# Gated cross-attention and expert routing: the second scattered copy of the rows gets a buffer of its own

### What does this kernel compute?

```python
# x (32, 56, 256), ctx (32, 1500, 256), mask (32, 1500); 16 heads of 16; 8 experts, the best 2 of each token
hs = layernorm(x)
q, k, v = hs @ Wq.T + bq, ctx @ Wk.T + bk, ctx @ Wv.T + bv       # split into heads
scores = where(mask > 0.5, q . k / 4, -1e4), clipped to +-50
delta = rs * ((softmax(scores) . v) @ Wo.T + bo)
x = x + tanh(g_xattn) * (layernorm(delta) * ln_gamma + ln_beta)
y = layernorm(x)
probs, experts = softmax(top2(y @ w_router))
x = x + tanh(g_ffn) * sum over the two experts of probs * (relu(y @ w_fc) ** 2 @ w_proj)
```

### What was edited?

The second scatter no longer reads `y_row`. GpSimd copies the row and its second label into a new buffer `y_copy` (two copies) and scatters from there; VectorE's `relabel` is gone, and `y_rows` waits for the first scatter's landing and for GpSimd's copies, no longer for the second scatter's landing. In the last pair, the first expert tile is turned between the second and third of the last four scores, with its evacuations beside it. The two parts of the table of tiles move to other units of the last pair (8 and 9, before 9 and 10), and the routing weights of the first 14 pairs to a later step of the experts.

```diff
--- before.py
+++ after.py
@@ -154,6 +154,7 @@
         w_tok = sb("w_tok", [P, 2, NE])
         acc = sb("acc", [P, NP, D])
         y_row = sb("y_row", [P, 2, WR])
+        y_copy = sb("y_copy", [P, WR])
         zero_row = sb("zero_row", [P, WR])
         held = [sb(f"held_{i}", [P, 1]) for i in range(3)]
 
@@ -304,7 +305,7 @@
         sent = [sem(f"sent{i}") for i in range(2)]
         tab_done = sem("tab_done")
         dest_done = sem("dest_done")
-        relabelled = sem("relabelled")
+        copied = sem("copied")
         diff_done = sem("diff_done")
         e21_done = sem("e21_done")
         weights_done = sem("weights_done")
@@ -450,7 +451,8 @@
             pool.memset(zero_row[:, :], 0.0).then_inc(ones_done, 1)
             pool.memset(ones[:, :], 1.0).then_inc(ones_done, 1)
             pool.memset(y_row[:, :, :], 0.0).then_inc(ones_done, 1)
-            pool.wait_ge(ones_done, 5)
+            pool.memset(y_copy[:, :], 0.0).then_inc(ones_done, 1)
+            pool.wait_ge(ones_done, 6)
 
             def inv_std(ln, i):
 
@@ -473,11 +475,17 @@
                 if r == 0:
                     pool.wait_ge(slot_done, j + 1)
                     pool.wait_ge(zeroed, 16 * NE * min(j + 1, CAP // P))
+                    source = y_row[0:PW, j % 2, :]
                 else:
-                    pool.wait_ge(relabelled, j + 1)
+
+                    wait(pool, sent[1], 16 * j)
+                    pool.tensor_copy(y_copy[0:PW, 0:D], y_row[0:PW, j % 2, 0:D]).then_inc(copied, 1)
+                    pool.tensor_copy(y_copy[0:PW, D:D + 1].bitcast(i32), dest_i[0:PW, j, 1:2]).then_inc(copied, 1)
+                    pool.wait_ge(copied, 2 * j + 2)
+                    source = y_copy[0:PW, :]
                 wait(pool, sent[r], 16 * j)
                 pool.indirect_dma_start(slot_rows[:, :], bass.IndirectOffsetOnAxis(ap=slot_i[0:PW, j, r:r + 1], axis=0),
-                                        y_row[0:PW, j % 2, :], None).then_inc(sent[r], 16)
+                                        source, None).then_inc(sent[r], 16)
 
             def pair(i, first=False, late=False):
 
@@ -673,6 +681,17 @@
                 pe.matmul(bank[0:PW, :], yT_hi[:, 1, ts], wr_2[:, 1, :, :], start=False, stop=True, skip_group_check=True)\
                     .then_inc(lg_done, 1)
 
+            def turn(u):
+
+                pe.wait_ge(rows_in[u % RR], 16 * (u // RR + 1))
+                if u == 0:
+                    pe.wait_ge(v_evac, NP * UN)
+                wait(pe, yslo_done, u)
+                for h in range(SH):
+                    for k in range(KD):
+                        last = pe.transpose(turn_ps[:, k, h * P:(h + 1) * P], rows[:, u % RR, k * P:(k + 1) * P], ident[:, :])
+                last.then_inc(turned, 1)
+
             def rank(i):
 
                 js = ranked(i)
@@ -721,6 +740,8 @@
                     if first and q == 0:
                         pe.wait_ge(v_evac, 2)
                     scores(i, c + 1)
+                    if not more:
+                        turn(0)
                     scores(i, c + 2)
                     if more:
                         kv_part(n, 1, slot, 0, freed.get(q, ()))
@@ -773,17 +794,6 @@
             for i in range(1, NP):
                 pair(i)
 
-            def turn(u):
-
-                pe.wait_ge(rows_in[u % RR], 16 * (u // RR + 1))
-                if u == 0:
-                    pe.wait_ge(v_evac, NP * UN)
-                wait(pe, yslo_done, u)
-                for h in range(SH):
-                    for k in range(KD):
-                        last = pe.transpose(turn_ps[:, k, h * P:(h + 1) * P], rows[:, u % RR, k * P:(k + 1) * P], ident[:, :])
-                last.then_inc(turned, 1)
-
             def hidden_turn(u):
 
                 pe.wait_ge(sq_done, u + 1)
@@ -836,10 +846,9 @@
 
             pe.wait_ge(welo_done, NW)
             pe.wait_ge(tab_done, 2)
-            turn(0)
+            turn(1)
             for d in range(GC, 0, -1):
                 pv(NP - 1, PC - d)
-            turn(1)
             pe.wait_ge(exp_done, B * NC)
             of = {}
             for u in range(UT):
@@ -917,6 +926,11 @@
                 wait(act, x1_done, i)
                 act.dma_start(xr[0:PW, :], a["x"][bass.ds(i * PW, PW), :]).then_inc(xr_in, 16)
 
+            def turned_high(u):
+                act.wait_ge(turned, u + 1)
+                wait(act, fc_done, u - YS + 1)
+                act.activation(ys_hi[:, u % YS, :, :], turn_ps, ACT.Copy).then_inc(yshi_done, 1)
+
             def second_of_two(part):
 
                 cols = slice(0, NS) if part == 0 else slice(NS, NP)
@@ -942,6 +956,8 @@
                         x_transposed(i + 2)
                     if u == 10 and not first:
                         y_transposed(i - 1)
+                    if u == 11 and final:
+                        turned_high(0)
                     exps(i, 2 * u)
                     if half == 1:
                         exps(i, 2 * u + 1)
@@ -977,11 +993,6 @@
             pair(NP - 2, late=True)
             pair(NP - 1, late=True, final=True)
 
-            def turned_high(u):
-                act.wait_ge(turned, u + 1)
-                wait(act, fc_done, u - YS + 1)
-                act.activation(ys_hi[:, u % YS, :, :], turn_ps, ACT.Copy).then_inc(yshi_done, 1)
-
             def relu(u):
                 act.wait_ge(fc_done, u + 1)
                 wait(act, sq_done, u - 1)
@@ -996,7 +1007,6 @@
                     act.wait_ge(sq_done, u + 1)
                     act.activation(h_hi[:, u % NB, :, 0:PW * 2], shown(h_sq, u), ACT.Copy).then_inc(hhi_done, 1)
 
-            turned_high(0)
             turned_high(1)
             for u in range(UT):
                 if u + 2 < NU:
@@ -1143,20 +1153,14 @@
                 statistics(2, i, acc[:, i, :])
 
             def y_rows(i):
-                for r in range(2):
-                    wait(dve, sent[r], 16 * (i - 1))
+                wait(dve, sent[0], 16 * (i - 1))
+                wait(dve, copied, 2 * (i - 1))
                 if i < NS:
                     dve.tensor_copy(label(i), dest_i[0:PW, i, 0:1])
                 normalised(2, i, y_row[:, i % 2, 0:D], acc[:, i, :]).then_inc(y_done, 1)
 
             def label(i):
                 return y_row[0:PW, i % 2, D:D + 1].bitcast(i32)
-
-            def relabel(i):
-
-                for j in ranked(i):
-                    dve.wait_ge(sent[0], 16 * (j + 1))
-                    dve.tensor_copy(label(j), dest_i[0:PW, j, 1:2]).then_inc(relabelled, 1)
 
             def y_low(i):
                 dve.wait_ge(yhi_done, i + 1)
@@ -1294,6 +1298,10 @@
                         if more:
                             v_evac_step(i * PG + q + 1, half, (q + 1) % 2)
                             k_lo_evac(i * PG + q + 1, half, (q + 1) % 2)
+
+            def turned_low(u):
+                dve.wait_ge(yshi_done, u + 1)
+                dve.tensor_tensor(ys_lo[:, u % YS, :, :], turn_ps, plain(ys_hi[:, u % YS, :, :]), ALU.subtract)                    .then_inc(yslo_done, 1)
 
             def x_statistics(i):
                 dve.wait_ge(xq_in, 16 * (i + 1))
@@ -1345,12 +1353,12 @@
                     route_difference(0)
                 if u == 7 and final:
                     tiles_of_experts()
+                if u == 8 and final:
+                    tile_starts()
                 if u == 9 and final:
-                    tile_starts()
-                if u == 10 and final:
                     tile_table()
-                if u == 9:
-                    relabel(i)
+                if u == 11 and final:
+                    turned_low(0)
                 if u == 7:
                     if not first:
                         delta_statistics(i - 1)
@@ -1404,7 +1412,7 @@
             dve.wait_ge(wr_split, 16)
             dve.tensor_copy(wr_2[:, :, 0, :], wr[:, :, :]).then_inc(wr_split, 1)
             dve.tensor_copy(below[:, :], below_c).then_inc(below_done, 1)
-            dve.wait_ge(ones_done, 5)
+            dve.wait_ge(ones_done, 6)
             dve.tensor_copy(zero_row[:, D:D + 1].bitcast(i32), spare_c).then_inc(dest_done, 1)
             dve.tensor_copy(dest_i[:, :, :], dest_c.rearrange("p (j r) -> p j r", r=2)).then_inc(dest_done, 1)
             dve.memset(cum_b[:, :, :], 0.0).then_inc(below_done, 1)
@@ -1416,10 +1424,6 @@
                 pair(i)
             pair(NP - 2, late=True)
             pair(NP - 1, late=True, final=True)
-
-            def turned_low(u):
-                dve.wait_ge(yshi_done, u + 1)
-                dve.tensor_tensor(ys_lo[:, u % YS, :, :], turn_ps, plain(ys_hi[:, u % YS, :, :]), ALU.subtract)                    .then_inc(yslo_done, 1)
 
             def hidden_low(u):
                 dve.wait_ge(hhi_done, u + 1)
@@ -1453,8 +1457,9 @@
             def beside_experts(at):
 
                 if at == 0:
+                    o_evac_step(NP - 1, 1)
+                if at == 4:
                     route_weights(0)
```

(2 more changed lines are left out.)

### What does the profiler show before the change?

The page is one execution under the profiler, slowest core; times in us unless marked ns, Lnnn a source line. Parts: engine busy times, 40 slices in busy tenths (PEclk is TensorE's granted clock), DMA queues, the critical chain, the costliest instruction groups (busy, mean ns, idle before and its releaser), DMA issues.

```text
span 1264.3 us, 55985 instructions
## 1 busy us (share of the span) xinstructions
PE 1152.3 (91%) x24824; PEld 1103.8 (87%) x24824; DVE 861.4 (68%) x2017; ACT 664.5 (53%) x846; POOL 146.0 (12%) x157
## 2 busy tenths in 40 slices
PE   4899999989989898989989898989999898988884
PEld 4899999989989898989979898989999897977774
DVE  4567676766757575766757676766777576766676
ACT  2466565645555454645545464645565454644432
POOL 0000000010101001010101101010101001022431
PEclk9899999999989898998989899999999898999988
DMA  5122222221222232232223232221232122104305
GB/s 161 55 81 82 80 83 81 82 89 55 79 75 76 79 87 63 82 88 55 79 59 86 83 85 65 83 88 55 79 89 69 51 61 71 45 25 117 101 32 160
DMA packets 59489, 98.58 MB, mean 78 GB/s; under 512 B 14515, under 2 KB 42035, under 8 KB 59251
## 3 DMA queue, kind: packets, MB, share of 16 engines
q1 hardware_dynamic: 49538, 79.55, 22.6%
q10 hardware_dynamic: 6832, 8.92, 2.0%
q0 software_dynamic: 2880, 6.53, 1.4%
HBM read 70.32 MB, written 24.71 MB: 75 GB/s over the span
## 4 chain that ended last, share of the span: by engine, by line
PE 46%; issue 27%; DVE 11%; DMA 8%; POOL 5%; SPq 1%; ACT 1%; DVEq 0%; POOLq 0%; ACTq 0%
PE v_ps L593 13%; PE k_ps L596 12%; PE sc_ps L619 10%; DMA slot_rows<-y_row,slot_i 7%; PE o_ps L634 6%; POOL rstd L458 2%; DVE prob L1273 2%; DVE vst L1065 1%; POOL slot_rows L479 1%; DVE kl L1050 1%; PE sc_ps L536 1%; PE sc_ps L537 1%; PE sc_ps L538 1%; DVE acc L1505 1%; POOL xr L463 1%
## 5 line engine op out<-in xcount | busy, mean ns | idle before, releaser
L888 ACT ACTIVATE prob<-sc_ps,m_bias 125x896 f32<-125x896 f32 x384 | 377.8, 1009 | 347.4 <-PE sc_ps L619 346.9
L593 PE MATMUL v_ps<-wv_hi,c_hi 64*125 64x256 f32 x1520 | 320.0, 291 | 2.7 <-DVE c_lo L1056 2.6
L596 PE MATMUL k_ps<-c_hi,wk_hi 64*128 64x500 f32 x760 | 314.5, 414 | 0.0
L593 PE MATMUL v_ps<-wv_lo,c_hi 64*125 64x256 f32 x1520 | 308.5, 283 | 0.0
L593 PE MATMUL v_ps<-wv_hi,c_lo 64*125 64x256 f32 x1520 | 307.8, 283 | 0.0
L596 PE MATMUL k_ps<-c_lo,wk_hi 64*128 64x500 f32 x760 | 300.6, 396 | 0.0
L596 PE MATMUL k_ps<-c_hi,wk_lo 64*128 64x500 f32 x760 | 299.1, 393 | 0.0
L1065 DVE TENSOR_TENSOR vst<-v_ps,rowv 125x512 f32<-125x512 f32 x191 | 131.2, 687 | 206.7 <-PE v_ps L593 206.7
L593 PEld LDWEIGHTS v_ps<-wv_hi,c_hi 64*125 64x125 f32 x1520 | 234.2, 190 | 17.7 <-issue 5.7
L1273 DVE TENSOR_SCALAR prob<-prob 125x896 f32<-125x896 f32 x384 | 232.9, 619 | 21.3 <-ACT prob L888 20.7
L619 PE MATMUL sc_ps<-q_hi,kh 64*125 64x224 f32 x1536 | 235.9, 272 | 7.2 <-ACT prob L888 7.2
(11 more groups left out here) (190 smaller groups left out, 1663.1 us busy)
## 6 DMA issues: line engine op xcount, KB each, us to landing
raw<-in_ctxT SPq DMA_DIRECT2D x96, 500.0 KB, 3.8
slot_rows<-zero_row SPq DMA_DIRECT2D x112, 132.0 KB, 3.8
rows<-slot_rows SPq DMA_DIRECT2D x32, 132.0 KB, 2.3
w_raw<-in_we ACTq DMA_DIRECT2D x16, 256.0 KB, 4.5
rec<-inv_scratch SPq DMA_DIRECT2D x64, 56.0 KB, 2.1
expert_out<-expert_rows SPq DMA_DIRECT2D x6, 448.0 KB, 8.7
xq<-in_x ACTq DMA_DIRECT2D x16, 112.0 KB, 3.9
xr<-in_x ACTq DMA_DIRECT2D x16, 112.0 KB, 3.8
```

The lines of the kernel that those rows point to most:

```text
L593: v_last = pe.matmul(v_ps[0:TC, j * D:(j + 1) * D], c_s[v_rows, cs], w_m[v_rows, k, :], start=begin and j == 0, stop=end, skip_group_check ...
L596: k_last = pe.matmul(k_ps[:, half, 0:TG], w[k_rows, k, ws], c_m[k_rows, :], start=begin, stop=end)
L888: act.activation(prob[0:TC, c % PB, :].rearrange("p (c n) -> p c n", c=2), sc_ps[0:TC, 2 * (c % 2):2 * (c % 2) + 2, 0:NH * S // 2], ACT.Ex ...
```

### How long did it take before?

| what | value |
| --- | --- |
| time, median of 3 runs (lowest to highest) | 1258.14 us (1255.47 to 1264.72) |
| the profiled execution: its own time, its span | 1266.1 us, 1264.3 us |
| TensorE, VectorE, ScalarE, GpSimd busy, share of the span | 91%, 68%, 53%, 12% |
| mean granted clock of TensorE | 0.958 |
| the stretch 80 to 151.9 us: granted clock, TensorE busy | 1.00, 71.86 of 71.90 us |
| the stretch 356 to 427 us: granted clock, TensorE busy | 0.96, 66.57 of 71.00 us |
| VectorE's label copies ahead of a row write (L1149), the first three, start | 152.0, 215.92, 284.2 us |
| the same, three later ones in a row | 355.13, 425.82, 497.22 us |
| GpSimd's addition of 112x256 (L463), shortest, median, longest | 0.723, 0.730, 1.114 us |
| last scatter: issued on GpSimd; first load of a tile of slots issued | 1131.96; 1135.80 us |
| first turn of a tile on TensorE; first expert matmul | 1138.15; 1141.82 us |

### What happened to the run time?

The edit saved 4.5% of the run time.

The changed kernel takes 1202.97 us (median of 4 runs, 1201.73 to 1205.12) against 1260.21 us before on the same chip (4 runs, 1255.47 to 1264.72): a ratio of 0.955, 95% interval 0.951 to 0.959, some 57 us less. The two profiled executions lie 64.0 us apart (spans of 1264.3 and 1200.3 us), mostly because the one of before, 1266.1 us, was 5.9 us above its median; what follows is counted in these two.

A forecast was written before the change was run, and what follows sets the result against it. TensorE was taken to bound the attention stage, running dry once per pair from the fourth on. 1258 us less 77 for the pairs' idle time and lost clock, plus 4 at the seam, gave 1185 us, range 1172 to 1204.

The forecast's parts named there:

- The main cause: Attention: TensorE waits 53.0 us in 13 places for rows, VectorE 48.2 us for the second scatter; the wait should shrink to tenths.
- GpSimd's copies are in time: Row write: GpSimd, free at about 419.3, should end both copies near 421.2, before VectorE arrives at about 421.7.
- Idle time and lost clock: Attention pairs: 4.1 us idle plus 2.5 us lost clock, about 6.6 us a pair; 11 x 6.6 + 4.2 = 77 us.
- The clock's part: Behind each stall: granted clock 0.50 and 0.67, so about 5 us of work would have taken about 2.5; counted for eleven.
- the first stall cost no clock: First of the pairs' stalls: no lost clock, so it counts 4.2 us instead of 6.6.
- The cross-check with the early pairs: Row writes: 63.9 us apart in pairs without a scatter, about 71 in later ones, said to agree with 6.6 us a pair.
- The seam between attention and experts: Last pair: second scatters about 1.5 us later, first expert tile turned before the last two scores; 4 us given back.
- The base: Whole kernel: the time before the change, 1258 us, from which the forecast gain was subtracted.
- The way to slower: GpSimd's copies end as late as the landing, stalls stay, seam adds 4 to 5 us: about 1263; slower had chance 0.02.

### Why was the prediction right, and which of its terms were off?

**The main cause, as forecast: VectorE no longer waits for the second scatter to land.** TensorE ran dry once per pair, since the rows it turns could not be written before the scatter of that buffer had landed. The wait was 53.0 us in 13 places and is 0.9 us. With the second buffer alone and nothing else of the change the kernel took 1200.87 us against 1261.11 us before; with the whole change, but the row write made to wait for that landing again, it took 1275.28 us. Neither the moved turn of the first tile nor the table or the weights carry any of the gain.

**GpSimd's copies are in time: right.** The step took 0.73 us for the row's copy from an addition of the same size, and up to 0.9 us for the label's. They took 0.45 and 0.57 us (medians over 14), and in the pair looked at they ended 1.7 us before VectorE came. The Trainium skill, GPSIMD Engine Reference, section 4.1 (Engine selection), has two-input operations on GpSimd about twice as slow as on VectorE and one-input operations at roughly line rate. The trace agrees roughly: an addition of 112x256, with two inputs, takes GpSimd 0.73 us and VectorE 0.42 us; with one input, GpSimd's copy takes 0.45 us and VectorE's row write 0.40 us.

**Idle time and lost clock, 77 us forecast for the pairs: 68.6 us measured. Both terms were about right, and one was missing.** The forecast was 49.3 us idle (11 x 4.1 + 4.2) and 27.5 us clock (11 x 2.5). The wait for the row fell by 52.1 us, and a small wait of TensorE for VectorE by 2.7 us (3.1 to 0.4). In the 13 pairs TensorE's busy time for the same 19622 matmuls fell by 22.2 us (857.9 to 835.8): the products with the values among them rose by 7.3 us (139.8 to 147.1), and all others fell by 29.5 us, at a granted clock of 1.00 where it had been 0.96. The products also stop now for nothing that the trace shows, 8.5 us in all. 52.1 + 2.7 + 29.5 - 7.3 - 8.5 = 68.5. So the products with the values cost 15.8 us that no step of the forecast had. They do so with the second buffer alone, too (8.7 us of stops, 181.1 us of busy time in the whole run against 172.5 before). Why is open.

The clock's part was read behind one stall and taken for eleven. Windows of the trace before, from row write to row write, show TensorE's busy time in the pair behind a stall (span, then busy time; the granted clock stands third from the end):

```profile
215.98:284.27 68.29, 64.26 (x1511) 61.74 (x1511) 48.56 (x116) 38.61 (x46) 7.02 (x7) 1.00 0.30 91
284.27:355.20 70.93, 65.92 (x1510) 63.25 (x1510) 48.62 (x115) 38.50 (x45) 7.11 (x7) 0.96 0.26 76
...
569.31:641.59 72.28, 66.74 (x1510) 64.09 (x1510) 48.51 (x115) 38.58 (x45) 7.10 (x7) 0.95 0.27 75
...
920.83:989.69 68.86, 64.13 (x1510) 61.64 (x1510) 48.51 (x114) 38.48 (x45) 7.11 (x7) 0.99 0.28 79
```

And how long TensorE stood still for the row at the start of the last three of these (the first stall, a long one, the short one; idle time in brackets):

```profile
284.73 0.41 PE L664 MATMUL k_ps<-cst,y_row 112*128 112x112 f32 x2 [4.16 <-DVE y_row L1044]
...
569.77 0.63 PE L664 MATMUL k_ps<-cst,y_row 112*128 112x112 f32 x2 [4.95 <-DVE y_row L1044]
...
921.29 0.41 PE L664 MATMUL k_ps<-cst,y_row 112*128 112x112 f32 x2 [0.60 <-DVE y_row L1044]
```

The pair ahead of all stalls has 64.3 us of busy time. Behind a stall of 4.95 us it is 66.7 us, behind the first one 65.9 us, behind the one of 0.60 us 64.1 us: there the granted clock was 0.99. That the first stall cost no clock, as the forecast had it, was read from a window that ends at it; its loss comes in the next one. That eleven pairs lost clock, as it said, is luck: the first stall belongs to them, and the one of 0.60 us does not. Over eleven pairs the 29.5 us are 2.7 us each, and the net 22.2 us are 2.0 us each; 2.5 us were forecast.

That the clock falls for the idling is shown by two runs with 32 needless matmuls in the stall of the kernel before, 256 and 128 columns wide: mean granted clock 0.983 and 0.982 against 0.958, and 15 to 17 us less busy time without those matmuls. Neither run became faster (1260.48 and 1266.41 us), because stops of TensorE for nothing that the trace shows grew by 17 and 20 us; how much time the clock alone gives back is not shown.

**The cross-check with the early pairs misled.** A pair without a scatter took 63.9 us, and that was read as what all pairs would come to. A pair now takes 65.1 us. The window of that early pair in the trace before:

```profile
152.08:215.98 63.90, 63.66 (x1508) 61.35 (x1508) 46.39 (x97) 38.42 (x46) 4.33 (x5) 1.00 0.28 83
```

Of the 1.2 us, 0.6 are busy time (64.3 a pair after the change against 63.7) and 0.6 idle time (0.8 against 0.2). It is hardly other work: the later pairs have two matmuls more, for the ranks, some 0.1 us. It is again the products with the values, which stop, and which after the change are busy for 11.4 us from 345.8 to 410.8 where they were 10.6 us in the early pair. With the copies made earlier their stops fell from 8.5 to 2.5 us in all, but other stops and busy time came in their place, and a pair still took 65.0 us.

**The seam between attention and experts, 4 us given back: right in size, in part for another reason.** From the last group's products to the first expert matmul it took 13.3 us before and 17.2 us after. The forecast put this on scores and exponentials that wait behind the first tile's turn, besides scatters that come later. Of the 3.9 us, 1.0 lies ahead of that turn, which now begins 10.5 us behind those products and not 9.6 us: the last scatter is issued later by 0.9 us. The other 3.0 us lie behind it (6.6 us against 3.7), where the granted clock is 0.50 for 3.4 us after TensorE has waited 7.8 us for the rows. With the turn put back the stretch takes 16.2 us, so the turn is 1.0 us of it; the rows come late as well, and the last products run at a granted clock of 0.52 and take 3.65 us from the first turn to the second, where they took 2.05 us at 1.00. The forecast had the late rows, but not this lowered clock.

**The base, and how close it was.** The sum was taken off a median of 1258 us from three runs, with terms read from an execution of 1266.1 us. The median of the kernel before was 1260 to 1263 us in later runs; the gain between medians is 57 us where the profiled executions are 64 us apart. So the 18 us by which the result, 1203 us, lies above the forecast of 1185 us are some 8 us in the pairs, 7 us by which that execution was no typical one, 2 us of the base and under 1 us at the seam. The range ended at 1204 us: the direction and the cause came out as forecast, the range held by 1 us.

**The way to slower** was that the copies end as late as the landing, about 1263 us. They did not. With the row write made to wait for the landing behind the copies the kernel takes 1275 us, worse than that. The copies delay the scatter there by 1.04 us a pair, but TensorE's wait for the row was no longer than before (48.3 us against 53.0); the slower products with the values are in that run as well (8.3 us of stops, 7.8 us more busy time), and the rest of the excess is not explained.

### What carries over to other kernels?

When a buffer's reuse waits for a store to land, a copy to a second buffer by an engine with time to spare turns a wait for the memory into a wait for a copy: here some 1 us of GpSimd's time in place of 6 us from issue to landing. Count what such a stall costs twice, as idle time and as TensorE's busy time before and after for the same matmuls. Take the clock's part from all the stalls, not from one, and split the busy time by kind of matmul: here one kind that became slower hid a quarter of what the others gained. A pair without the suspect is only a lower bound for the others, and filling a stall with needless matmuls shows the clock but has a cost of its own.

### What was not expected of the hardware?

- A scatter of 112 rows of 1056 bytes took a median of 6.1 us from issue to landing in the trace before; three of the four in the last pair took 2.6 us, the other 3.3 us. The Trainium skill, DMA: Bandwidth & Descriptors, section Anatomy of one DMA — SWDGE (gpsimd) path, has a fixed part of about 2.0 us plus the bytes at 436 GB/s; for 118 KB that makes an estimate of 2.3 us. The 2.6 us come near it, the 6.1 us don't. Those scatters had a 500 KB load issued at about the same time (419.44 in the trace before, both), the ones in the last pair had none. The shortest of the second scatters ahead of the last pair, 3.6 us, was issued at 917.05 and the load 0.73 us later; it is the one behind the stall of 0.60 us. That the load is the reason is likely from this, but no run tested it.
- GpSimd's copy of one column took longer (0.57 us) than its copy of 256 columns (0.45 us) in the same pairs.
- 32 matmuls of 128 columns took 45.4 / 12 = 3.8 us, those of 256 columns 48.9 / 12 = 4.1 us, at full clock with weights loaded ahead of each.
- TensorE stops, often in the middle of a run of small matmuls, for nothing that the trace shows: 0.7 us in all such rows before, 10.5 us after, 17.8 and 20.8 us with needless matmuls added. The stops come with a slower pace of these matmuls (172.5 us busy before, 178.3 to 181.4 us in every other run). Moving GpSimd's copies changed them (10.5 to 6.4 us); the cause is open.
